# Reordering around the second layer's feed-forward, with expert units moved behind a search and masked keys

**Profile.** The page is one execution under the profiler, slowest core; times in us unless marked ns, Lnnn a source line. Parts: engine busy times, 40 slices in busy tenths (PEclk is TensorE's granted clock), DMA queues, the critical chain, the costliest instruction groups (busy, mean ns, idle before and its releaser), DMA issues.

```text
span 602.2 us, 12491 instructions; the slowest of 8 cores (592.1 to 602.2 us)
## 1 busy us (share of the span) xinstructions
PE 542.1 (90%) x4485; PEld 437.0 (73%) x4485; DVE 366.0 (61%) x1099; ACT 278.0 (46%) x670; POOL 224.0 (37%) x391
## 2 busy tenths in 40 slices
PE   4799999999988899869988799999999995999898
PEld 2577878788764799747977467676786783789897
DVE  5588988888856865685454275636464746762311
ACT  2277978788674653423214122222232124454443
POOL 6667678776326206020463236330010264220000
PEclk9999999999999998969998799989798998899999
DMA  7554463352304231004305300000000000000000
GB/s 151 150 153 127 118 174 104 85 140 57 104 3 144 71 82 35 2 1 128 111 1 171 110 0 1 1 1 1 1 1 7 5 2 0 2 1 1 0 10 10
DMA packets 38679, 34.08 MB, mean 57 GB/s; under 512 B 7469, under 2 KB 33397, under 8 KB 38490
## 3 DMA queue, kind: packets, MB, share of 16 engines
q1 hardware_dynamic: 37610, 32.73, 20.0%
q10 hardware_dynamic: 1008, 0.56, 0.4%
HBM read 22.77 MB, written 0.26 MB: 38 GB/s over the span
## 4 chain that ended last, share of the span: by engine, by line
PE 56%; DVE 8%; ACT 3%; issue 2%; POOL 1%; DVEq 0%; ACTq 0%; POOLq 0%
PE ps L1332 52%; PE ps L1336 3%; DVE arena L2555 1%; ACT arena L921 1%; DVE xl L2602 1%; ACT arena L892 1%; DVE arena L2647 0%; POOL arena L3152 0%; DVE st L457 0%; DVE nmx L2235 0%; DVE smx L2230 0%; DVE cand L2562 0%; POOL rstd L474 0%; ACT oT L895 0%; ACT L1186 0%
## 5 line engine op out<-in xcount | busy, mean ns | idle before, releaser
L1332 PE MATMUL ps<-arena 77*32 77x128 f32 (+12 forms) x3520 | 404.2, 290 | 11.5 <-POOL arena L3152 2.6
L1332 PEld LDWEIGHTS ps<-arena 128*128 128x128 f32 (+7 forms) x3520 | 320.0, 151 | 67.4 <-issue 28.5
L892 ACT ACTIVATE arena<-ps 128x256 f32<-128x256 f32 (+4 forms) x185 | 64.8, 368 | 73.6 <-PE ps L1336 38.5
L977 ACT ACTIVATE arena<-ps 77x512 f32<-77x512 f32 x128 | 72.2, 588 | 3.9 <-PE ps L1332 2.7
L1336 PE MATMUL ps<-eye,arena 128*128 128x128 f32 (+2 forms) x294 | 54.1, 291 | 19.2 <-DVE arena L2402 6.6
L1336 PEld LDWEIGHTS ps<-eye,arena 128*128 128x128 f32 (+2 forms) x294 | 35.7, 147 | 38.9 <-issue 24.7
L2318 DVE TENSOR_REDUCE smx<-ps 128x4 f32<-128x308 f32 x64 | 50.2, 786 | 6.9 <-PE ps L1332 6.2
L2729 DVE TENSOR_TENSOR arena<-ps,arena 128x384 f32<-128x384 f32 x24 | 13.4, 559 | 41.4 <-PE ps L1332 41.4
L1313 ACT ACTIVATE arena<-ps,b 128x256 f32<-128x256 f32 x64 | 26.8, 470 | 25.5 <-PE ps L1332 25.0
L3125 POOL TENSOR_TENSOR arena<-band,kern 128x768 f32<-128x768 f32 x12 | 18.4, 1535 | 45.7 <-DMA b<-b_dram 23.3
L1214 ACT ACTIVATE arena<-ps 128x336 f32<-128x336 f32 (+1 forms) x40 | 12.3, 352 | 48.5 <-PE ps L1336 48.5
(11 more groups left out here) (308 smaller groups left out, 752.6 us busy)
## 6 DMA issues: line engine op xcount, KB each, us to landing
arena<-arena SPq DMA_DIRECT2D x36, 128.0 KB, 2.5
arena<-arena SPq DMA_DIRECT2D x54, 57.8 KB
arena<-w_dram SPq DMA_DIRECT2D x8, 256.0 KB, 3.3
arena<-w_dram SPq DMA_DIRECT2D x1, 2048.0 KB, 9.1
arena<-bfly_up_dram SPq DMA_DIRECT2D x7, 256.0 KB, 3.2
arena<-bfly_dn_dram SPq DMA_DIRECT2D x7, 256.0 KB, 2.7
xl<-x_dram SPq DMA_DIRECT2D x3, 512.0 KB, 4.4
arena<-arena SPq DMA_DIRECT2D x24, 64.0 KB, 2.6
```

The lines of the kernel that those rows point to most:

```text
L892: e.activation(out_, in_, ACT.Copy).then_inc(s[name], 1)
L977: e.activation(PT0[0:NT, b % 2, 4 * k:4 * k + 4, :].rearrange("p h q -> p (h q)"), ps[0:NT, st_bank(b, k), :], ACT.Exp, scale=HD ** -0.5). ...
L1332: return e.matmul(o_, lhsT, rhs, start=start, stop=stop)
```

**Starting point.**

| what | value |
|---|---|
| time, median of 3 runs (lowest to highest) | 609.77 us (601.46 to 623.15) |
| the profiled execution | 603.99 us |
| its span, slowest core (all cores) | 602.2 us (592.1 to 602.2) |
| mean granted TensorE clock of that core | 0.955 |
| TensorE busy | 542.1 us, 90% of the span |
| VectorE, ScalarE, GpSimd busy | 366.0, 278.0, 224.0 us |

**Reference program.**

```python
# L0 feed-forward: every expert takes its best tokens over all 32 batches
probs = softmax(xt @ Wg);  cap = T // E
_, top_idx = top_k(probs.T, cap)               # the search for each expert's threshold
...
for e in range(E):                             # 8 experts
    out = out + gate[:, None] * (gelu(xt @ W1[e]) @ W2[e])

# L1 attention: 16 heads of 64 dimensions, 77 context tokens for each batch
q = lat @ Wq;  k, v = split(ctx @ Wkv)
attn = softmax(clip(einsum('bhnd,bhsd->bhns', q, k) * D ** -0.5, -11, 11))

# L1 feed-forward: up and down matrices, each followed or led by 9 butterfly stages
h = gelu(butterfly(x @ W_exp + b_exp, up_weights) + up_bias)
y = butterfly(h, down_weights) @ W_con + b_con + down_bias

# L2 attention: scores per head, zeroed above the diagonal, a 3x3 convolution, masked softmax
attn = einsum('bhqd,bhkd->bhqk', q, k) * scale
```

**Patch.**

`BUSY` takes the expert units out of six half rounds of the search (k = 16 to 26, even); every later unit comes six places later, and TensorE does two instead of four units between the search and the placement products. L1's keys are copied twice, once with the dimensions of the odd heads scaled by 0 (`kT1`) and once with those of the even heads (`kU1`, in rows of xl no longer used), so that a score product takes all 128 rows in place of 64. In L1's feed-forward the first step's hidden products come before the last batch's projection, the psum banks of hidden (`FB`) and output (`YB`) change, the second step's down products come behind L2's first queries and keys, and VectorE interleaves L2's first layer norm and makes the first masked query, which GpSimd made. GELU's table is loaded behind the last exponential. GpSimd's first butterfly stages wait for the probabilities (`s_sel`, 5).

```diff
@@ -112,6 +112,7 @@
     (F32, 2, D), (F32, D), (F32, NE))
+KEY_BATCHES = -(-8 * OWN * NT // XL)
 L0X_FLOATS = sum(math.prod(s[1:]) // (1 if s[0] is F32 else 2) for s in L0X_SHAPES)
@@ -207,7 +208,7 @@
         taken = sb("taken", [P, OWN * NE])
-        ln1 = sb("ln1", [P, 4])
+        ln1 = sb("ln1", [P, 6])
         wup = sb("wup", [P, F1])
@@ -399,6 +400,7 @@
         cT = cTw[:, 0:OWN * NT]
+        kU1 = xl[:, OWN:OWN + KEY_BATCHES, :].rearrange("p b d -> p (b d)")[:, 0:8 * OWN * NT].rearrange("p (c b t) -> p c b t", c=8, b=OWN)
@@ -576,6 +578,9 @@
             return A[name].partition_broadcast(n)
+        FB = (3, 5, 2, 7)
+        YB = (1, 4)
@@ -711,7 +716,7 @@
-        BUSY = ()
+        BUSY = (16, 18, 20, 22, 24, 26)
@@ -1047,7 +1052,8 @@
                 whole = ps[:, key_bank(c), 0:OWN * NT].rearrange("p (b t) -> p b t", b=OWN)
-                copy(kT1[:, c], whole, l1c, "k_act")
+                e.activation(kT1[:, c], whole, ACT.Identity, scale=ln1[:, 4:5])
+                e.activation(kU1[:, c], whole, ACT.Identity, scale=ln1[:, 5:6]).then_inc(l1c["k_act"], 1)
@@ -1055,6 +1061,7 @@
+            l0r.wait(e, "route", (OWN + KEY_BATCHES - 1) // 2, 1)
             for c in range(4):
@@ -1178,22 +1185,22 @@
                         queries(1, 6)
+                    if b == OWN - 1 and c == 3:
+                        e.activation(warm[:, :], ones[:, 0:1], ACT.Gelu)
             e.wait_ge(s_fold_pe, 1)
...
                     l1f.wait(e, "up_ps", i, c + 1)
-                    e.activation(h1_1[:, c, :], ps[:, c, 0:2 * P], ACT.Gelu, bias=gbias[:, c:c + 1]).then_inc(l1f["h1"], 1)
+                    e.activation(h1_1[:, c, :], ps[:, FB[c], 0:2 * P], ACT.Gelu, bias=gbias[:, c:c + 1]).then_inc(l1f["h1"], 1)
                 if after:
...
             hT_copy(l1f, 0, 4)
-            l1x.wait_end(e, "xup")
             e.wait_ge(s_fold_out, 2)
...
-            l1f.wait_end(e, "xup")
             e.wait_ge(s_w["l2"], 16 * len(LOADS["l2"]))
@@ -1744,7 +1751,7 @@
             turn(ps[:, 2, 0:P], thr_b).then_inc(s_sel_pe, 1)
-            for k in range(TRY, TRY + 4):
+            for k in range(TRY, TRY + 2):
                 next(side, None)
@@ -1758,7 +1765,7 @@
             m.then_inc(s_sel_pe, 1)
-            for k in range(TRY + 4, UNITS_END):
+            for k in range(TRY + 2, UNITS_END):
                 next(side, None)
@@ -1787,8 +1794,7 @@
                     h = head1(c, j)
-                    r = HD1 * (h % 2)
-                    m = mm(ps[0:NT, 2 + c % 2, j * P:(j + 1) * P], kT1[r:r + HD1, h // 2, b, :], qT1[r:r + HD1, h // 2, b, :])
+                    m = mm(ps[0:NT, 2 + c % 2, j * P:(j + 1) * P], (kT1, kU1)[h % 2][:, h // 2, b, :], qT1[:, h // 2, b, :])
                 m.then_inc(l1x["s_ps"], 1)
@@ -1824,6 +1830,21 @@
             tokens(1)
+            def hidden1(i):
+                if i == 0:
+                    e.wait_ge(s_fold_out, 2)
+                l1f.wait(e, "hT", i, 1)
+                for c in range(4):
+                    mm(ps[:, FB[c], 0:2 * P], wup[:, c * P:(c + 1) * P], both(hT[:, :, :])).then_inc(l1f["up_ps"], 1)
+            def down1(i):
+                for u in range(2):
+                    for c in range(4):
+                        if u == 0:
+                            l1f.wait(e, "h1", i, c + 1)
+                        m = mm(pair(YB[i])[:, u, :], h1_1[:, c, u * P:(u + 1) * P], wdn[:, c, :], c == 0, c == 3)
+                m.then_inc(l1f["y_ps"], 1)
             def folded_out():
@@ -1852,6 +1873,7 @@
                     hT_turn(l1f, 0, 4)
+                    hidden1(0)
                 if now:
@@ -1871,27 +1893,10 @@
                     attend(b, 3)
-            l1x.wait_end(e, "xup")
-            def step(i, before, after):
-                if i == 0:
-                    e.wait_ge(s_fold_out, 2)
-                l1f.wait(e, "hT", i, 1)
-                for c in range(4):
-                    mm(ps[:, c, 0:2 * P], wup[:, c * P:(c + 1) * P], both(hT[:, :, :])).then_inc(l1f["up_ps"], 1)
-                if after:
-                    hT_turn(l1f, i + 1, 4)
-                l1f.wait(e, "xup", i, 0)
-                for u in range(2):
-                    for c in range(4):
-                        if u == 0:
-                            l1f.wait(e, "h1", i, c + 1)
-                        m = mm(pair(6)[:, u, :], h1_1[:, c, u * P:(u + 1) * P], wdn[:, c, :], c == 0, c == 3)
-                m.then_inc(l1f["y_ps"], 1)
-            pipelined(step)
-            l1f.wait_end(e, "xup")
+            down1(0)
+            hT_turn(l1f, 1, 4)
+            hidden1(1)
             e.wait_ge(s_w["l2"], 16 * len(LOADS["l2"]))
@@ -1992,9 +1997,12 @@
             queries_keys(0, 0)
+            down1(1)
             for s in range(OWN):
...
                 for t in range(NCH):
+                    if s == 0 and t == 1:
+                        l1f.wait_end(e, "xup")
                     scores(*of(s), t)
@@ -2697,16 +2705,20 @@
                     e.tensor_scalar(keepm.rearrange("p n t -> p (n t)"), m8, -1.0, 1.0, ALU.mult, ALU.add).then_inc(s_masks, 1)
+                    e.tensor_tensor(gbias[:, :], wupT[:, :, D], upb[:, :], ALU.add).then_inc(s_fold_out, 1)
                     layer_norm(l1f, 0, 1)
...
             layer_norm(l1f, 1, 0)
-            e.tensor_tensor(gbias[:, :], wupT[:, :, D], upb[:, :], ALU.add).then_inc(s_fold_out, 1)
             layer_norm(l1f, 1, 1)
+            update_dve(e, l1f, 0, 5, YB[0])
+            l1f.wait(e, "xup", 0, 1)
+            layer_norm(l2x, 0, 0)
+            l1f.wait(e, "hT_ps", 1, 1)
+            layer_norm(l2x, 0, 1)
             e.tensor_scalar(negm.rearrange("p n t -> p (n t)"), m8, NEG, None, ALU.mult).then_inc(s_masks, 1)
-            update_dve(e, l1f, 0, 5, 6)
-            l1f.wait(e, "xup", 0, 1)
-            layer_norm(l2x, 0)
-            update_dve(e, l1f, 1, 5, 6)
+            l2x.wait(e, "qT", 0, 1)
+            e.tensor_tensor(qM[:, 0], windows(qT2[:, 0, :]), over(over(hmask2[:, :], 1, GBLK), 3, RB), ALU.mult).then_inc(l2x["qM"], 1)
+            update_dve(e, l1f, 1, 5, YB[1])
@@ -3084,6 +3096,7 @@
+            e.wait_ge(s_sel, 5)
             cross_stage_of(0, 2 * P, wdn[:, :, :], dn_a)
@@ -3154,7 +3167,6 @@
             bias_pool(e, l2x, 0, 3)
-            prepare(0, 0)
             for i in range(STEPS):
@@ -3248,7 +3260,8 @@
         "w1_0": a["L0_ffn_W1"], "w2_0": a["L0_ffn_W2"],
-        "ln1": col("L1_xattn_ln_l_w", "L1_xattn_ln_l_b", "L1_xattn_ln_c_w", "L1_xattn_ln_c_b"),
+        "ln1": np.concatenate([col("L1_xattn_ln_l_w", "L1_xattn_ln_l_b", "L1_xattn_ln_c_w", "L1_xattn_ln_c_b"),
+                               (width[:, None] // HD1 == np.arange(2)[None, :]).astype(np.float32)], axis=1),
         "wq1": a["L1_xattn_Wq"], "wkv1": a["L1_xattn_Wkv"], "wo1": a["L1_xattn_Wo"],
```

**Predicted.** The prediction took TensorE to bound nearly all of the kernel, with gains where it idles or runs at its lower clock. It summed 6 + 1 + 3 + 1 + 0.5 - 1.5 = 10 us off a profiled 604: 595 us, range 587 to 606.

**After the run.** Faster: a run takes 2.8% less time than it did.

The kernel after takes 590.6 us, median of its timed runs, the kernel before 609.8 us; the ratio is 0.972, with a 95% interval of 0.966 to 0.978. The chip has a slower state in some executions, and the ratio leaves those out. The profiled execution took 587.5 us against 604.0 us, and its slowest core spans 585.7 us against 602.2 us. The median of the eight cores' spans fell from 597.7 to 584.2 us, the granted clock of the slowest core rose from 0.955 to 0.968.

What follows compares the result with a forecast made beforehand.

Steps and rivals of the forecast that it cites:

- Six units leave the rounds of the search, about 6 us earlier: Search rounds: counts queue behind six expert units of 1.0 to 1.1 us each on TensorE; removing them brings counts about 6 us earlier.
- 6.56 us idle is all that can be won, I take 6: After the search: moved units cover TensorE's 6.56 us wait for VectorE's normalized tokens; of 8 us earlier, 6 us won.
- the third point: After the search: the slow clock behind TensorE's wait, 0.60 in that window, gives back about 1 us.
- The slow clock gives back about 1: Behind TensorE's 6.56 us wait after the search: clock of 0.60 in that window recovers, about 1 us won.
- The border of the two layers, 3 us and 1 for the clock: Second layer's feed-forward into third layer's scores: VectorE makes the masked query, down products fill the wait; 3 us, plus 1 clock.
- The clock term: Second layer's feed-forward into third layer's scores: 1 us won from the clock, besides 3 us from the reordering.
- the first half: Second layer's feed-forward: hidden products moved ahead of the last projection, claimed to gain little; no separate size given.
- Masked keys, 0 to 1 us won, doubled copies 1 to 2 us lost: Second layer's scores: twice the rows, same 128 columns, 0 to 1 us won; eight more key copies start the search 1 to 2 us later.
- The strongest case against, a projection held back by the hidden products: Projection held back 2 us delays second half's layer norm; copies hold up early search rounds; no clock regained: 607 us, slower 0.07.

**Why the prediction was right, and which of its steps missed.**

The prediction was 595 us, faster, with a range of 587 to 606 us, and 590.6 us was measured. Direction and range were right, and the ratio of 0.972 is the outcome "faster by over 2%", to which it gave 0.38, less than to "within 2%" (0.55). The sum behind it took 10 us off the profiled execution, where 16.5 us were measured (604.0 to 587.5 us). That it came so near is in part luck, because its errors had both signs: the moved units were put too high (7 against 4.1 us), the border of the second and third layers (4 against 7.8 us) and the masked keys with their copies (1 us lost against 3.9 us won) too low.

The main cause of the gain is the reordering at the border of the second and third layers. The measure is the time from the search's first count to the end, the median of the eight cores of one execution: it fell from 409.4 to 397.1 us with the whole change, so by 12.3 us, by 7.8 us with the reordering alone, by 4.1 us with the moved units alone and by 3.9 us with the masked keys alone. The time of the slowest core does not separate the parts as well: its ratios are 0.990 (0.983 to 0.997) with the reordering, 0.996 (0.991 to 1.001) with the units and 0.992 (0.988 to 0.996) with the keys. The median core's span, over all executions of each, fell from 598.4 to 589.9, 594.7 and 595.3 us and gives the same first place. The three parts add up to 15.8 us, more than the whole. Why is not shown; in the profiled execution of the kernel after, four cores of eight took 45.5 to 45.9 us for most of the second layer's attention and the other four 43.2 to 43.8 us, and a lower clock on the four is the difference.

**"Six units leave the rounds of the search, about 6 us earlier": wrong.** The search became 2.1 us shorter in the kernel after (54.8 to 52.7 us, 1.4 us of it on cores that kept the full clock), and 2.0 us with the units moved alone. On a core at full clock TensorE was busy for 50.5 of 54.1 us of the search before and 45.8 of 52.7 us after: 4.7 us of work left and 3.3 us of idle time came in its place. Three of the six rounds hold two folds of the butterflies each, and a fold's product waits for ScalarE's copy of the one before, whose psum bank it writes and whose result it reads. The unit had filled that wait; without it the trace shows 0.78 us idle, twice, released by the copy. The last two of the six rounds hold no fold; there the next count waits for VectorE, 1.52 us at one count against 0.71 us before.

**"6.56 us idle is all that can be won, I take 6": wrong.** That wait did disappear, and VectorE's wait for the placement products fell from 3.81 to 1.00 us on seven of eight cores, as the two units taken from ahead of them should do. But between the threshold and the first query TensorE's idle time went from 7.2 to 2.2 us while its work went from 10.7 to 15.6 us, because six units more stand behind the search, and then a table load of 1.28 us holds the tokens: the stretch took 17.9 us before and 17.8 us after. Of the 5.0 us of idle time that left this stretch, 3.3 us had come up in the search. What the units gave besides the shorter search is clock, the third point.

**"The slow clock gives back about 1": too small.** The first eight queries and what stands with them, up to the second layer's first score, took 6.7 us before, 4.7 us with the units moved alone and 3.8 us after the whole change. Together the two first points and this one had been put at 7 us; with the units moved alone 4.1 us were measured.

**The border of the two layers, 3 us and 1 for the clock: right in mechanism, half the size.** The down products fill the wait for the masked query as said, and the wait of 2.57 us for GpSimd is gone. From the first query to the third layer's first score 4.1 us were won with the reordering alone, near the 3 us. The clock term was mis-sized: from the third layer's first score to the end 3.2 us were won, not 1. Before, TensorE ran at 0.53 and then 0.79 of its clock behind the border; after, at 1.00. Putting the down products back ahead of the queries, in the kernel after, returned 1.7 us of wait and 1.4 us behind it. That the first half, the hidden products ahead of the last projection, gains little fits: from the transposes of the last batch to the third layer's first score 3.6 us were won (20.2 to 16.6 us), of which the down products put back return 1.7 us and the mask on GpSimd 0.8 us, so that about 1.1 us are left for it, with the earlier load of GELU's table, if the parts add.

**Masked keys, 0 to 1 us won, doubled copies 1 to 2 us lost: far too small a gain, and a cost that hardly came.** The keys alone made the kernel 3.9 us faster. With the products put back on 64 rows in the kernel after, and nothing else changed, the first query to the third layer's first score rose from 66.6 to 71.4 us, and the kernel took 599.1 us. A query product with a group of score products of four heads takes 1.66 us with 64 rows and 1.31 us with 128. The kernel before shows these pauses too, 0.33 us without a weight load ahead of four of its groups, 0.07 to 0.17 us ahead of those behind other products, and 0.16 us or more at the other end, and the prediction looked at the length of the products alone. The cost of the copies was overrated: ScalarE's exponential that starts the search stood 0.09 to 0.4 us behind the end of VectorE's subtraction before, and in the kernel after 0.26 us on five cores (on the slowest, 182.54 against 182.28 us) and 0.93 to 1.07 us on three. With the keys alone the search was 0.7 us longer at the median, and its first count came at 187.6 us against 188.1 us before, so no later start was seen.

**The strongest case against, a projection held back by the hidden products:** from the transposes of the last batch to its update of x 5.6 us passed before and 7.5 us after, so it was held back by 1.9 us, as described. The case still did not come: with the reordering alone the third layer's first scores stood 4.1 us closer to the first query than before.

**What to carry to other kernels.**

Work taken out of a loop that looks bound by one engine pays only until the next chain in it binds: list what each round must wait for (here product, copy, and the product that reads the copy; in the late rounds the count) ahead of counting the removed products. Where products over fewer rows alternate with products over all 128, look at the pauses between the weight loads and not at the length of the products; zeros in the unused rows can be cheaper, as they were here by 3.6 us over sixteen groups. Filling a wait of TensorE with independent products can be worth about twice the wait, because the clock behind it comes too (here 1.7 and 1.4 us), but what had been hidden in the wait, such as a table load, comes onto the path.

**What the runs showed of the hardware that was not expected.**

- The score products of four heads over 64 rows, with a query product over 128 rows on either side, cost 0.35 us more than the same products over 128 rows: 0.33 us without a weight load ahead of them and 0.16 us behind, against 0.03 us and none. Behind other products the pause ahead was 0.07 to 0.17 us.
- A wait of 1.76 us in front of L2's scores was followed by twelve convolution products in 4.51 us, in place of 3.04 us, at a granted clock of 0.66 in place of 1.00. The kernel before, with a wait of 2.57 us, took 5.25 us for them.
- In one execution four of eight cores that ran the same program fell to 0.50 of the clock for some 12 us in the second layer's attention, with score products over 64 rows; the other four did not. Over eight traces such a long fall stood on six of the 32 cores with 64 rows and on none of the 32 with 128. The cause is open.
